# Two transformer layers: the last quarter of the tokens in two single-tile groups

### What is the reference?

```python
def _L0_ffn_ref(x, W1, W2, Wr):                    # 8 experts, hidden width 512, the best 2 of 8 weigh in
    ...                                            # gate: softmax of the two largest router logits
    h = jax.nn.silu(jnp.einsum('btd,efd->btef', x, W1))
    y = jnp.einsum('btef,edf->bted', h, W2)        # the "down" products
    return jnp.einsum('bte,bted->btd', gate, y)

def _L1_xattn_ref(x, mem_seq, mem_mask, rms_scale, q_w, kv_w, out_w):   # 4 heads of 32, one key/value head
    ...                                            # RMS norm, rotary positions, masked softmax, output product

def _L1_ffn_ref(x, W, Wp, bp, sim, temp, Wd0, Wu0, Wd1, Wu1, Wd2, Wu2, Wd3, Wu3):
    base = jnp.einsum('bcd,od->bco', x, W)
    ...                                            # lw: softmax over 4 low-rank experts; only the best one is kept
    return base + res                              # res = lw[best] * (x @ Wd.T @ Wu.T) of that expert

x = x + _L0_xattn_ref(_layernorm(x), ctx, ctx, ...)
x = x + _L0_ffn_ref(_layernorm(x), ...)
x = x + _L1_xattn_ref(_layernorm(x), ctx, mask, ...)
x = x + _L1_ffn_ref(_layernorm(x), ...)
```

### Which lines change?

The last quarter becomes two groups of one tile each (groups 3 and 4 of five; groups 0 to 2 are the quarters as before). In the loop's last quarter `down` multiplies only the first tile's rows; the hidden rows of that quarter are kept in free memory, and `last_tile_down` multiplies the second tile's rows after the loop, one expert at a time between the steps of the first tile's second attention. The exponentials of the third quarter (and the turning of their result, `turn`) move from unit 12 (11) of the last loop to its end, its `values1`, `normalise1` and `out1_proj` behind the loop; the step `gated_down_rows` of the second quarter moves from unit 9 to 10 there, and `last_product` from 11 to 13. All steps behind the loop are done for groups of one tile, in the new order below, and the output of the last quarter is stored in two parts.

```diff
+NG = 5
+FIRST, COUNT, SLOT = (0, 2, 4, 6, 7), (2, 2, 2, 1, 1), (0, 0, 0, 0, 1)
...
+        def hidden_rows(u):
+            k = u - (NQ - 1) * UQ
+            if k < 0 or k >= 12:
+                return H[:, u % NH, :]
+            if k < 8:
+                return flat[:, 7 * SQ + k * S:7 * SQ + (k + 1) * S]
+            return Wst[:, k - 8, :]
...
@@ scalar
+                if 1 <= m < 3 and k == 12:
+                    exp1(m - 1)
+                if 1 <= m < 3 and k == 15:
+                    turned_copy(m - 1, 0)
+                    turned_copy(m - 1, 1)
...
             nc.scalar.preload_act_table(ACT.Exp)
+            exp1(2)
+            turned_copy(2, 0)
+            turned_copy(2, 1)
             zt_copy(2, 3)
             q1_high(3)
             zt_copy(3, 2)
-            exp1(3, 0, TQ)
+            exp1(3)
             turned_copy(3, 0)
-            turned_copy(3, 1)
             gated_down_copy(2)
+            zt_copy(2, 4)
+            q1_high(4)
             low_rank_exp(2)
             zt_copy(3, 3)
+            exp1(4)
+            turned_copy(4, 0)
             low_rank_exp(3)
             gated_down_copy(3)
+            zt_copy(3, 4)
+            low_rank_exp(4)
+            gated_down_copy(4)
@@ vector
             gated(E * NQ - 1)
             norm_stats(2, 3)
+            gated(E * NQ)
+            normalise1(2)
+            rotate(3)
+            gated(E * NQ + 1)
+            q1_low(3)
+            gated(E * NQ + 2)
+            gated(E * NQ + 3)
             residual1(2)
-            rotate(3)
             norm_stats(3, 2)
-            q1_low(3)
+            gated(E * NQ + 4)
             subtract_max(3, 0)
-            subtract_max(3, 1)
+            gated(E * NQ + 5)
+            gated(E * NQ + 6)
             lengths(2)
             choose_one(2)
+            gated(E * NQ + 7)
+            norm_stats(2, 4)
             normalise1(3)
+            rotate(4)
             margins(2)
-            residual1(3)
-            norm_stats(3, 3)
+            q1_low(4)
             weights_one(2)
             base_residual(2)
             finish(2)
+            residual1(3)
+            norm_stats(3, 3)
+            subtract_max(4, 0)
             lengths(3)
             choose_one(3)
+            normalise1(4)
             margins(3)
+            weights_one(3)
+            residual1(4)
+            norm_stats(3, 4)
             base_residual(3)
-            weights_one(3)
             finish(3)
+            lengths(4)
+            choose_one(4)
+            margins(4)
+            base_residual(4)
+            weights_one(4)
+            finish(4)
@@ tensor
+            def last_tile_down(e):
+                n = E * NQ + e
+                pe.wait_ge(silu_ok, UNITS)
+                pe.wait_ge(y_used, n - NY + 1)
+                for pair in range(PAIRS):
+                    for i in range(2):
+                        last = nc.tensor.matmul(PS[:, 2 + n % NY, 0:P], hidden_rows((NQ - 1) * UQ + e * PAIRS + pair)[:, i * SQ + P:(i + 1) * SQ], W2s[:, e, 2 * pair + i, :],
+                                                start=(pair == 0 and i == 0), stop=(pair == PAIRS - 1 and i == 1))
+                    last.then_inc(down_ok, 1)
...
                 down(u)
+                if m >= 1 and k == (11, 11, 15)[m - 1]:
+                    turn(m - 1, 0)
+                    turn(m - 1, 1)
...
-            pe.wait_ge(y_used, NQ * E - 2)
+            last_tile_down(0)
+            values1(2)
             transposes(2, 3)
-            keep_clock(2)
+            last_tile_down(1)
             q1_proj(3)
-            transposes(3, 2)
-            keep_clock(4)
-            nat1(3)
+            last_tile_down(2)
+            last_tile_down(3)
+            out1_proj(2)
+            last_tile_down(4)
+            nat1(3)
+            last_tile_down(5)
+            transposes(3, 2)
+            last_tile_down(6)
             projections(2)
-            keep_clock(4)
+            last_tile_down(7)
             turn(3, 0)
-            turn(3, 1)
-            keep_clock(2)
             values1(3)
             gated_down_rows(2)
-            keep_clock(8)
-            out1_proj(3)
+            transposes(2, 4)
+            keep_clock(2)
+            q1_proj(4)
             last_product(2)
             keep_clock(2)
+            out1_proj(3)
+            keep_clock(2)
+            nat1(4)
             transposes(3, 3)
             keep_clock(2)
+            turn(4, 0)
             projections(3)
             base_product(3)
-            keep_clock(6, 1)
+            values1(4)
+            keep_clock(4)
             gated_down_rows(3)
+            out1_proj(4)
             last_product(3)
+            keep_clock(2)
+            transposes(3, 4)
+            keep_clock(2)
+            projections(4)
+            base_product(4)
+            keep_clock(6)
+            gated_down_rows(4)
+            last_product(4)
```

More of the change, by code:

```diff
@@ L167, in fused_layers @@
         OUT0 = (5, 5, 6, 7)
[L168 to L177, removed]
+        TURN2 = (6, 6, 6, 0, 3)
+        QK = (7, 7, 7, 1, 4)
+        NAT1 = ((6, 7), (6, 7), (6, 7), (6,), (2,))
+        PV1 = (6, 6, 6, 0, 3)
+        OUT1 = (7, 7, 7, 1, 4)
+        TURN3 = (5, 5, 5, 0, 3)
+        PD = (5, 5, 5, 1, 4)
+        GD = (5, 5, 5, 6, 2)
+        LAST = (5, 5, 5, 0, 3)
+        UP = (5, 5, 5, 6, 5)
         ROUTES = (slice(0, 2), slice(2, 4), slice(4, 8))
@@ L181, in quarter, with group, span_of, group_columns @@
             return slice(q * TQ, (q + 1) * TQ)
+        def group(g):
+            return slice(FIRST[g], FIRST[g] + COUNT[g])
+        def span_of(layer, g):
+            return quarter(g) if layer == 1 else group(g)
+        def group_columns(g):
+            return slice(FIRST[g] * P, (FIRST[g] + COUNT[g]) * P)
+        def slot(g, t=None):
+            if t is None:
+                return slice(SLOT[g] * P, (SLOT[g] + COUNT[g]) * P)
+            return slice((SLOT[g] + t) * P, (SLOT[g] + t + 1) * P)
+        def turn_of(layer, g):
+            return layer - (g == NQ)
+        def hidden_rows(u):
[5 more added lines that the diff above has]
+            return Wst[:, k - 8, :]
         def columns_of(q):
@@ L214, in _ @@
                 sp.dma_start(Wst[:, e - NST, :], up_w[e]).then_inc(ld_up[e - NST], 16)
[L215 to L218, removed]
+            for g in range(NG):
+                sp.wait_ge(x1_ok[g], 2)
+                sp.dma_start(out_d[:, group(g), :], X[:, group(g), :]).then_inc(stored, 16)
+            sp.wait_ge(stored, 16 * NG)
         @block.gpsimd
@@ L233, in inverse_root @@
             def inverse_root(layer, q):
-                pool.wait_ge(stats_ok[q], layer)
-                nc.gpsimd.tensor_tensor(rstd[:, quarter(q)], ve[:, quarter(q)], mhalf[:, quarter(q)], ALU.pow).then_inc(rstd_ok[q], 1)
-                pool.wait_ge(rstd_ok[q], layer)
+                ts = span_of(layer, q)
+                pool.wait_ge(stats_ok[q], turn_of(layer, q))
+                nc.gpsimd.tensor_tensor(rstd[:, ts], ve[:, ts], mhalf[:, ts], ALU.pow).then_inc(rstd_ok[q], 1)
+                pool.wait_ge(rstd_ok[q], turn_of(layer, q))
             def split_weights(e):
@@ L249, in proj_norms @@
                 pool.wait_ge(pss_ok, q + 1)
-                nc.gpsimd.tensor_tensor(rn[:, quarter(q)], ss[:, quarter(q)], mhalf[:, quarter(q)], ALU.pow).then_inc(prn_ok, 1)
+                nc.gpsimd.tensor_tensor(rn[:, group(q)], ss[:, group(q)], mhalf[:, group(q)], ALU.pow).then_inc(prn_ok, 1)
                 pool.wait_ge(prn_ok, q + 1)
@@ L322, in _ @@
             proj_norms(2)
+            inverse_root(2, 4)
             inverse_root(3, 3)
             proj_norms(3)
+            inverse_root(3, 4)
+            proj_norms(4)
         @block.scalar
@@ L407, in zt_copy, with exp1 @@
             def zt_copy(layer, q):
-                act.wait_ge(zt_ps[q], layer)
-                copy(ZT[:, columns_of(q)], PS[:, (TURN2, TURN3)[layer - 2][q], 0:SQ]).then_inc(zt_ok[q], 1)
+                act.wait_ge(zt_ps[q], turn_of(layer, q))
+                copy(ZT[:, group_columns(q)], PS[:, (TURN2, TURN3)[layer - 2][q], slot(q)]).then_inc(zt_ok[q], 1)
             def q1_high(q):
                 act.wait_ge(q1_rot, q + 1)
[L413 to L419, removed]
+                copy(Q1hi[:, group_columns(q)], Qr[:, 0, slot(q)]).then_inc(q1_hi, 1)
+            def exp1(q):
+                act.wait_ge(rstd_ok[q], turn_of(2, q))
+                for t in range(COUNT[q]):
+                    k, row = FIRST[q] + t, Pn1[:, SLOT[q] + t, :]
+                    act.wait_ge(sub1_ok, k + 1)
+                    nc.scalar.activation(row, row, ACT.Exp, scale=rstd[:, k:k + 1]).then_inc(exp1_ok, 1)
             def turned_copy(q, t):
-                act.wait_ge(tr1_ps, TQ * q + t + 1)
+                act.wait_ge(tr1_ps, FIRST[q] + t + 1)
                 if q:
-                    act.wait_ge(pv1_ok, q)
```

(121 more changed lines are left out.)

54 lines of the change are left out of this document (29 added, 25 removed).

### Where does the old version spend its time?

One profiled execution on the slowest core, in us unless ns is written; L12 is line 12 of the kernel. 1 busy time (PEld: TensorE's weight loads), 2 busy tenths in 40 slices (PEclk: granted clock), 3 DMA queues, 4 the chain that ended last, 5 costly groups with the idle time before them and its releaser, 6 DMA issues.

```text
span 208.1 us, 3848 instructions
## 1 busy us (share of the span) xinstructions
PE 194.4 (93%) x1445; PEld 161.9 (78%) x1445; DVE 132.2 (64%) x424; ACT 91.7 (44%) x154; POOL 52.2 (25%) x60
## 2 busy tenths in 40 slices
PE   7989999978999999999998999998999998997992
PEld 5746554333699999999998899998899998875561
DVE  2699766577897979747561643752571672487794
ACT  2265783773343433352386234277234339404201
POOL 4226897005980104340000020130020111011120
PEclk9999999999999999999999999999999999999997
DMA  6997023100000000000000000000000000000000
GB/s 171 379 384 309 2 54 106 46 0 3 0 0 5 0 0 6 0 3 0 0 3 0 0 3 0 0 5 0 25 3 2 3 0 0 25 0 3 2 25 25
DMA packets 4988, 8.27 MB, mean 40 GB/s; under 512 B 413, under 2 KB 3178, under 8 KB 4714
## 3 DMA queue, kind: packets, MB, share of 16 engines
q1 hardware_dynamic: 4394, 7.33, 9.8%
q10 hardware_dynamic: 576, 0.71, 1.2%
HBM read 7.51 MB, written 0.52 MB: 39 GB/s over the span
## 4 chain that ended last, share of the span: by engine, by line
PE 61%; DVE 7%; ACT 4%; issue 3%; DVEq 0%; ACTq 0%
PE PS L1243 24%; PE PS L1228 7%; PE PS L1229 7%; PE PS L1232 7%; PE PS L1283 2%; PE PS L1254 2%; DVE PTs L781 2%; PE PS L1275 2%; ACT L419 1%; PE PS L990 1%; PE PS L1290 1%; ACT Pn L419 1%; PE PS L1320 1%; PE PS L1082 1%; ACT H L400 1%
## 5 line engine op out<-in xcount | busy, mean ns | idle before, releaser
L400 ACT ACTIVATE H<-PS 128x512 f32<-128x512 f32 x64 | 38.1, 596 | 69.2 <-PE PS L1232 68.9
L1243 PE MATMUL PS<-W2s,H 128*128 128x128 f32 x512 | 68.1, 277 | 0.0
L1243 PEld LDWEIGHTS PS<-W2s,H 128*128 128x128 f32 x512 | 62.6, 191 | 1.7 <-ACT H L400 0.8
L1228 PE MATMUL PS<-Zhi,W1hi 128*128 128x256 f32 x128 | 41.2, 322 | 2.1 <-ACT H L400 2.1
L1232 PE MATMUL PS<-Zlo,W1hi 128*128 128x256 f32 x128 | 36.1, 282 | 0.0
L1229 PE MATMUL PS<-Zhi,W1lo 128*128 128x256 f32 x128 | 36.0, 281 | 0.0
L236 POOL TENSOR_TENSOR rstd<-ve,mhalf 128x2 f32<-128x2 f32 x12 | 8.4, 700 | 95.3 <-DVE ve L501 95.3
L752 DVE SCALAR_TENSOR_TENSOR X<-PS,gate,X 128x128 f32<-128x128 f32 x64 | 19.4, 344 | 14.0 <-PE PS L1243 13.8
L1228 PEld LDWEIGHTS PS<-Zhi,W1hi 128*128 128x128 f32 x128 | 24.4, 191 | 3.5 <-ACT H L400 2.6
L1229 PEld LDWEIGHTS PS<-Zhi,W1lo 128*128 128x128 f32 x128 | 24.4, 190 | 0.0
L1232 PEld LDWEIGHTS PS<-Zlo,W1hi 128*128 128x128 f32 x128 | 24.1, 188 | 0.0
(11 more groups left out here) (179 smaller groups left out, 308.0 us busy)
## 6 DMA issues: line engine op xcount, KB each, us to landing
Wst<-up SPq DMA_DIRECT2D x8, 256.0 KB, 5.3
W2s<-down SPq DMA_DIRECT2D x2, 1024.0 KB, 11.4
C1s<-c SPq DMA_DIRECT2D x1, 749.0 KB, 7.6
W1s<-w SPq DMA_DIRECT2D x1, 583.0 KB, 8.8
X<-x SPq DMA_DIRECT2D x2, 256.0 KB, 4.9
out<-X SPq DMA_DIRECT2D x4, 128.0 KB, 1.8
C0s<-c ACTq DMA_DIRECT2D x1, 356.0 KB, 6.4
ctx<-ctx SPq DMA_DIRECT2D x1, 308.0 KB, 6.5
```

What stands on the lines that cost most here:

```text
L400: nc.scalar.activation(H[:, u % NH, :], PS[:, u % 2, :], ACT.Silu).then_inc(silu_ok, 1)
L1228: nc.tensor.matmul(to, hi, Zhi[:, columns_of(q)], start=(i == 0), stop=False)
L1243: last = nc.tensor.matmul(PS[:, 2 + n % NY, t * P:(t + 1) * P], H[:, u % NH, i * SQ + t * P:i * SQ + (t + 1) * P], W2s[:, e, 2 * pair + i, :],
```

### How fast was the old version?

| | us |
|---|---|
| median of 3 runs | 209.7 (209.67 to 209.93) |
| the profiled execution's own time | 209.84 |
| its span in the profile | 208.1 |
| TensorE busy | 194.4 (93%) |
| VectorE busy | 132.2 (64%) |
| ScalarE busy | 91.7 (44%) |

### What happened to the run time?

Change in run time: -0.43%.

| | before | changed |
|---|---|---|
| median, us | 209.81 (22 runs) | 209.38 (22 runs) |
| ratio to before | 1 | 0.9957 (95%: 0.9936 to 0.9978) |
| span of the profiled execution, us | 208.1 | 208.3 |
| its mean granted clock | 0.994 | 0.971 |
| VectorE busy, us | 132.2 | 136.2 |

The account below looks back on a forecast made before the run. TensorE paces the last quarter, then one long chain with VectorE busy 16.79 of 21.60 us. The second tile's chain starting at 188.2 us plus 19 us gave 207.2 us for the last residual; forecast 211.0 us, range 208.5 to 213.2 us.

Parts of the forecast that it names:

- a TensorE wait of 0.58 us: Last quarter of the loop: the third quarter's exponentials leave it, and with them a table change and this wait.
- the 1.4 us by which the prediction had the last residual later: End of the tail: last residual at 207.2 us instead of 205.81 us, from 188.2 + 19 us.
- the second tile's first transposition: Behind the loop, called first turning in the prediction: estimated at 188.2 us, against 184.31 us before for both tiles.
- The half of the down products that left the loop: Last quarter: half of each unit's down products leaves, about 0.5 us per unit, 8 us over 16 units.
- What was put in front of that first transposition: Behind the loop: about 4 us for the first tile's products and transposes, plus 0.5 us of waits.
- The chain from there on: Second tile, first transposition to last residual: 16 us with VectorE to itself, about 3 us more for first tile's steps.
- the choice of one expert: In the tail: 2.7 us for two tiles, hardly less for one, and done three times instead of two.
- The way to the other side: VectorE behind the loop: roughly 29 us starting some 9 us earlier, ending near 204.5 us; time 208.3 us; faster 0.29.

### Why was the prediction wrong?

**The main cause.** The kernel became 0.43% faster because the softmax rows' turning (`turn`, in which TensorE transposes them) moved ahead of the next `up` products in the second and third quarter of the loop. ScalarE there leaves the SiLU table for two exponentials and comes back, 3.6 us without a SiLU pass, and TensorE's next `up` waited for that pass. The turning, 1.0 us of products that need only the exponentials, now runs in the wait. That move alone, put into the kernel before, made it 1.77 us faster (207.92 against 209.69 us). The split last quarter, as it stands, loses time: the changed kernel without that move took 210.88 us, 1.19 us more than the kernel before. The sum of both, 0.58 us less, lies between the 0.43 us by which the medians differ and the 0.9 us by which the means do.

**The step that failed: a term was missing.** The prediction was 211.0 us and slower; it came out at 209.38 us, inside the range of 208.5 to 213.2 us and on the other side of the kernel before. Its sum had no term for the turning's new place ahead of the `up` products. The prediction had seen that the exponentials leave the last quarter of the loop and with them a TensorE wait of 0.58 us. But it read that wait from one quarter only, and did not ask where else it stands. The list of waits of the kernel before had the answer in one line: three waits of that kind, 2.1 us together. The diff had the other half: the turning was taken out of its old place and put between `down` and `up` for all three quarters. The missing term was worth 1.77 us, more than the 1.4 us by which the prediction had the last residual later.

**The loss by the split: nearly the right sum, by two errors that cancel.** The prediction had the last residual 1.4 us later. Counted from the start of the last quarter it ends 1.25 us later (60.27 against 59.02 us), and the split without the turning lost 1.19 us in the median. That this is near is luck. Inside that sum, the second tile's first transposition, with which its own chain begins, was put 3.9 us later than that of both tiles before; it comes 2.5 us later (40.01 against 37.52 us). The half of the down products that left the loop shortened it by 6.2 us up to its last SiLU pass (29.67 to 23.46 us), as forecast in kind: twelve units of 0.45 us, 5.4 us, and one wait less. What was put in front of that first transposition was over-sized, by 1.4 us in all. The chain from there on was put at 19 us and took 20.26 us (60.27 - 40.01).

**Why the chain was longer: the clock, which the prediction did not mention.** The new order leaves TensorE waiting for VectorE and ScalarE for 0.77 and 1.49 us shortly before 192.7 us, and there the granted clock falls from 1.00 to 0.50 for 10 us. With eight more idle products in those two waits the clock stayed at 1.00, the chain took 18.53 us instead of 20.26 us, and the kernel 207.08 us. Most of the difference, 1.43 us, arises in the stretch where the second tile's last transposition and the products after it stand behind idle products that take 1.2 us for two at the half clock and 0.7 us at the full one. So at the full clock the estimate of 19 us for the chain was 0.5 us too long, and the split is no loss: the last residual then ends 0.48 us earlier than before, counted from the start of the last quarter, and the smaller last store saves 0.3 us more.

**VectorE's share.** That the choice of one expert costs hardly less for one tile than for two held: 2.3 us against 2.7 us, and it is done three times. The way to the other side that the prediction named, some 29 us of VectorE's work starting 9 us earlier and ending near 204.5 us almost without waits, is not what made the kernel faster. From its last `gated` step of the loop, at 171.96 us, to the last residual at 204.72 us VectorE is busy for 25.2 of 32.8 us, and it waits 1.53 us for the projections of the last tile alone. That it ended so near 204.5 us is no sign of that way: with the turning put back it ended at 207.11 us.

**What stays open.** At the full clock the split is worth 0.8 us by the traces, and about 1 us by five executions with the turning put back and eight more idle products (208.71 against 209.69 us); nearer than that these runs do not tell. The move of the third quarter's exponentials behind the loop was not measured by itself; it is counted with the split. Why the clock fell in most executions of one kernel and not in the others was not found.

### What carries over to other kernels?

When a trace shows a wait of one engine behind another's change of work, here TensorE behind ScalarE's return to the SiLU table, count how often that place is passed, and look for work that needs only the earlier part of it: moved ahead by program order alone, 1 us of products was worth 0.84 to 0.89 us each time. In a diff with one large and one small part, price the small part by itself; here the small move in the loop gained 1.77 us and the rebuilt tail lost 1.19 us. When a tail is rearranged, look at TensorE's waits in the new order and fill them with idle products, and read the granted clock of the tail before judging the order: counted from the start of the last quarter, the same order ended 1.25 us later than before with the clock at half for 10 us, and 0.48 us earlier with eight more idle products that kept it. Idle products that come once the clock has fallen stand in the way themselves: here two of them took 1.2 instead of 0.7 us in front of the chain's next step.

### What did the runs show of the hardware?

The granted clock fell behind two waits of no more than 0.77 and 1.49 us, and with idle products in them it did not fall there; with the turning put back as well, it fell later in the traced execution, and five of ten kept a mean of 1.00. The kernel before has a TensorE wait of 1.30 us in its tail, at 188.77 us, and its clock stayed at 1.00. It is no fixed property of a program either: the changed kernel had a mean clock of 0.971 to 0.975 in twelve executions and of 0.989 to 1.000 in seven, about 1.9 us apart in their middle times (209.57 and 207.68 us), which is more than the whole change.

A wait in the profile can be smaller than its cost. In the third quarter of the loop the bracket on TensorE's `up` said 0.58 us, while the units behind it came 0.84 us earlier in the changed kernel, where the wait was gone. The bracket counts from a modelled end: the `down` group ahead of the wait starts at 140.39 us and is given 1.06 us, but where nothing waits the next `up` starts 0.81 us after such a group's start (106.33 and 107.14 us in the kernel before, for one), so that `up` could have started at 141.20 us, 0.83 us before it did. In the second quarter the bracket said 0.89 us and the units came 0.89 us earlier.
